# Perceiver block: the last five d2 weight pieces load as two column sides, with five pieces of the next step between their products

### What is the reference?

```python
x_norm = layer_norm(x, in_gamma, in_beta)
thought = x_norm[:, -1, :] @ agg_w + agg_b               # (B, 1024)
for _ in range(4):
    t = layer_norm(thought, pn_gamma, pn_beta)
    t = gelu(t @ d1_w + d1_b)                            # (B, 4096)
    thought = thought + (t @ d2_w + d2_b)                # (B, 1024)
broadcast = (thought @ bc_w + bc_b)[:, None, :]
gate = sigmoid(x @ gate_w + gate_b)
out = layer_norm(x + gate * broadcast, out_gamma, out_beta)
```

### What does the change do?

The five last d2 pieces (59 to 63) are stored with their columns sorted into two sides of 512, the first 128 columns of each quarter and the others. In step 0 all five first sides are loaded, then all five second sides. The first sides' products finish step 0's first half; pieces 0 to 4 of step 1 are multiplied next, and then the second sides of step 0. Later steps keep their order. The 13 streamed pieces are now 6, 10, 15, 19, 23, 28, 32, 36, 41, 45, 49, 54 and 58, so the five late ones and the five joined ones are resident. The ring loads of step 0 are no longer mixed with the gate's loads, and the ring loads of step 1 all follow the first landing of a second side.

```diff
-SPLIT = 5
-SPLIT_0 = 2
+LATE = 5
+JOIN = 5
+STREAM_FROM, STREAM_TO = 6, 58
...
-        streamed = [h for h in range(HALVES) if h * STREAMED % HALVES < STREAMED]
+        streamed = [STREAM_FROM + (2 * i * (STREAM_TO - STREAM_FROM) + STREAMED - 1) // (2 * STREAMED - 2) for i in range(STREAMED)]
         resident = [h for h in range(HALVES) if h not in streamed]
+        split_from = HALVES - 1 - LATE
...
+        late = range(split_from + 1, HALVES)
+        used_order = [(0, h) for h in range(split_from + 1)] + [(1, h) for h in range(JOIN)] + [(0, h) for h in late]
+        used_order += [(1, h) for h in range(JOIN, HALVES)]
+        used_order += [(step, h) for step in range(2, STEPS) for h in range(HALVES)]
...
             for k in range(KD):
                 sp.dma_start(gate_slot[k], gate_w[k]).then_inc(gate_in[k], 16)
-                if k % 2:
-                    load_through_ring(RING + k // 2)
             r = R_B
-            for turn in range(RING + KD // 2, STREAMED):
-                while r < RES and resident[r] < through_ring[turn][1]:
+            for turn in range(RING, STREAMED):
+                while resident[r] < through_ring[turn][1]:
                     load_resident(r)
                     r += 1
                 load_through_ring(turn)
-            for r in range(r, RES - HELD):
-                load_resident(r)
-            load_through_ring(STREAMED)
-            for r in range(RES - HELD, RES):
-                load_resident(r)
-            sp.wait_ge(res_in[(RES - HELD) % IN_FLIGHT], 16 * ((RES - HELD) // IN_FLIGHT + 1))
-
-            for turn in range(STREAMED + 1, ring_turn(LAST, streamed[RING])):
+            for side in range(2):
+                own = slice(side * BANK, (side + 1) * BANK)
+                for n, h in enumerate(late):
+                    r = RES - LATE + n
+                    if side == 0:
+                        if r in freed:
+                            sp.wait_ge(*freed[r])
+                        sp.wait_ge(res_in[r % IN_FLIGHT], 16 * (r // IN_FLIGHT))
+                    sp.dma_start(slots(r)[:, own], ffn_w[h][:, own]).then_inc(late_in[side][n], 16)
+            sp.wait_ge(late_in[1][0], 16)
+
+            for turn in range(STREAMED, ring_turn(LAST, streamed[RING])):
                 load_through_ring(turn)
...
             def d2_product(h, out, cols, start, stop):
 
                 i, at = h // PER % CHUNKS, h % PER
                 for n in range(QUARTERS):
+                    first = cols.start // P * BANK + n * P if h in late else n * W4 + cols.start
                     last = nc.tensor.matmul(out[32 * n:32 * n + NB, :], hidT[i][:, at, :],
-                                            piece_of(step, h)[:, n * W4 + cols.start:n * W4 + cols.stop], start=start, stop=stop)
+                                            piece_of(step, h)[:, first:first + cols.stop - cols.start], start=start, stop=stop)
                 return last
+
+            def late_products(step):
+
+                for h in late:
+                    if step == 0:
+                        pe.wait_ge(late_in[1][h - late.start], 16)
+                    d2_product(h, hid_bank(step, 0)[:, 0:P], slice(P, W4), h == late.start, h == HALVES - 1).then_inc(used, 1)
...
-                split_from = HALVES - 1 - (SPLIT if step else SPLIT_0)
                 for h in range(split_from):
+                    if step == 1 and h == JOIN:
+                        late_products(0)
                     wait_for(step, h)
...
-                for h in range(split_from + 1, HALVES):
-                    d2_product(h, hid_bank(step, 0)[:, 0:P], slice(P, W4), h == split_from + 1, h == HALVES - 1).then_inc(used, 1)
+                if step:
+                    late_products(step)
```

More of the change, by code:

```diff
@@ L125, in build @@
         STREAMED = HALVES - RES
-        streamed = [h for h in range(HALVES) if h * STREAMED % HALVES < STREAMED]
+        streamed = [STREAM_FROM + (2 * i * (STREAM_TO - STREAM_FROM) + STREAMED - 1) // (2 * STREAMED - 2) for i in range(STREAMED)]
         resident = [h for h in range(HALVES) if h not in streamed]
+        split_from = HALVES - 1 - LATE
+        assert resident[-LATE:] == list(range(split_from + 1, HALVES))
         def slots(first, count=1):
@@ L219, in build @@
         IN_FLIGHT = 16
-        HELD = 3
         res_in = [sem(f"res_in{r}") for r in range(IN_FLIGHT)]
@@ L224, in build @@
         bc_in = [sem(f"bc_in{q}") for q in range(KD)]
+        late_in = [[sem(f"late_in{side}_{n}") for n in range(LATE)] for side in range(2)]
         beta_in, gamma_in, out_done = sem("beta_in"), sem("gamma_in"), sem("out_done")
@@ L260, in build @@
         through_ring = [(step, h) for step in range(STEPS) for h in streamed]
+        late = range(split_from + 1, HALVES)
+        used_order = [(0, h) for h in range(split_from + 1)] + [(1, h) for h in range(JOIN)] + [(0, h) for h in late]
+        used_order += [(1, h) for h in range(JOIN, HALVES)]
+        used_order += [(step, h) for step in range(2, STEPS) for h in range(HALVES)]
         def used_to(step, h):
-            return step * HALVES + h + 1
+            return used_order.index((step, h)) + 1
         def ring_turn(step, h):
@@ L343, in _ @@
                 load_through_ring(turn)
-            for r in range(r, RES - HELD):
-                load_resident(r)
-            load_through_ring(STREAMED)
-            for r in range(RES - HELD, RES):
-                load_resident(r)
-            sp.wait_ge(res_in[(RES - HELD) % IN_FLIGHT], 16 * ((RES - HELD) // IN_FLIGHT + 1))
-            for turn in range(STREAMED + 1, ring_turn(LAST, streamed[RING])):
+            assert r == RES - LATE
+            for side in range(2):
[9 more added lines that the diff above has]
+            for turn in range(STREAMED, ring_turn(LAST, streamed[RING])):
                 load_through_ring(turn)
@@ L951, in wait_for @@
                     r = resident.index(h)
-                    pe.wait_ge(res_in[r % IN_FLIGHT], 16 * (r // IN_FLIGHT + 1))
+                    if h in late:
+                        pe.wait_ge(late_in[0][h - late.start], 16)
+                    else:
+                        pe.wait_ge(res_in[r % IN_FLIGHT], 16 * (r // IN_FLIGHT + 1))
             def d2_product(h, out, cols, start, stop):
@@ L1064 @@
     d2 = arr("L0_ffn_d2_w").reshape(QUARTERS, CHUNKS, -1, 32, d).transpose(1, 2, 0, 3, 4).reshape(-1, P, d)
+    tail = d2[-LATE:].reshape(LATE, P, QUARTERS, 2, -1).transpose(0, 1, 3, 2, 4).reshape(LATE, P, d)
     shared = {
@@ L1077 @@
         "agg_w": row_blocks(arr("L0_ffn_agg_w")),
-        "ffn_w": _np.concatenate([d1, d2], 0),
+        "ffn_w": _np.concatenate([d1, d2[:-LATE], tail], 0),
         "bc_w": row_blocks(arr("L0_ffn_bc_w")).transpose(1, 0, 2),
```

### Where does the old version spend its time?

The page is one execution under the profiler, slowest core; times in us unless marked ns, Lnnn a source line. Parts: engine busy times, 40 slices in busy tenths (PEclk is TensorE's granted clock), DMA queues, the critical chain, the costliest instruction groups (busy, mean ns, idle before and its releaser), DMA issues.

```text
span 280.8 us, 5565 instructions; the slowest of 8 cores (276.1 to 280.8 us)
## 1 busy us (share of the span) xinstructions
PE 235.3 (84%) x2486; PEld 124.9 (44%) x2486; DVE 70.3 (25%) x244; ACT 20.1 (7%) x38; POOL 22.1 (8%) x39
## 2 busy tenths in 40 slices
PE   6699848988955839999957766999999999999980
PEld 2699615436423212223302212248834883357840
DVE  3005671023654130200200000332033203320235
ACT  1105030000301000000000000000000000022002
POOL 7000003006000110000000000010001000120000
PEclk9898995989997788999975997999999999888885
DMA  6999999999999999999999996978878878999501
GB/s 193 319 289 351 334 318 351 338 335 338 330 334 320 329 346 320 338 331 345 327 340 310 353 327 215 283 222 242 247 235 270 250 232 254 306 326 330 202 0 75
DMA packets 20518, 80.77 MB, mean 288 GB/s; under 512 B 2680, under 2 KB 2824, under 8 KB 18448
## 3 DMA queue, kind: packets, MB, share of 16 engines
q1 hardware_dynamic: 20204, 80.43, 88.1%
q10 hardware_dynamic: 292, 0.01, 0.1%
HBM read 79.90 MB, written 0.52 MB: 286 GB/s over the span
## 4 chain that ended last, share of the span: by engine, by line
PE 61%; DMA 20%; DVE 13%; issue 2%; ACT 2%; POOL 1%; SPq 1%; DVEq 0%
PE ps L977 21%; PE ps L958 17%; DMA mem<-in_ffn_w_dram 14%; PE ps L857 6%; DMA mem<-in_theta_log_dram 5%; PE ps L939 4%; PE ps L914 3%; PE ps L871 1%; PE ps L880 1%; PE ps L828 1%; DMA mem<-in_x_dram 1%; PE ps L776 1%; PE ps L785 1%; DVE mem L606 1%; POOL mem L405 1%
## 5 line engine op out<-in xcount | busy, mean ns | idle before, releaser
L958 PE MATMUL ps<-mem 128*4 128x256 f32 (+1 forms) x1192 | 69.6, 374 | 11.6 <-DMA mem<-in_ffn_w_dram 11.6
L977 PE MATMUL ps<-mem 128*4 128x512 f32 (+1 forms) x512 | 62.9, 623 | 3.0 <-DVE mem L674 2.4
L958 PEld LDWEIGHTS ps<-mem 128*4 128x4 f32 x1192 | 44.2, 90 | 35.1 <-DMA mem<-in_ffn_w_dram 22.9
L977 PEld LDWEIGHTS ps<-mem 128*4 128x4 f32 (+1 forms) x512 | 18.2, 90 | 39.2 <-issue 37.9
L405 POOL TENSOR_TENSOR mem<-mem 128x4 f32<-128x4 f32 (+1 forms) x9 | 7.3, 813 | 198.3 <-DVE mem L661 151.0
L713 DVE STREAM_TRANSPOSE mem<-ps 128x128 f32<-128x128 f32 x12 | 3.8, 314 | 73.4 <-PE ps L958 73.1
L695 DVE STREAM_TRANSPOSE mem<-ps 128x256 f32<-128x256 f32 x16 | 7.2, 450 | 49.0 <-PE ps L977 48.8
L857 PE MATMUL ps<-mem 128*128 128x512 f32 x32 | 16.6, 683 | 0.8 <-DVE mem L609 0.8
L939 PE MATMUL ps<-mem 128*128 128x512 f32 x32 | 15.9, 618 | 0.0
L809 PE MATMUL ps<-mem 128*128 128x128 f32 x128 | 15.5, 288 | 0.0
L809 PEld LDWEIGHTS ps<-mem 128*128 128x128 f32 x128 | 15.5, 204 | 0.0
(11 more groups left out here) (152 smaller groups left out, 141.7 us busy)
## 6 DMA issues: line engine op xcount, KB each, us to landing
mem<-in_ffn_w_dram SPq DMA_DIRECT2D x103, 512.0 KB, 17.7
mem<-in_WqT_dram SPq DMA_DIRECT2D x4, 1024.0 KB, 16.1
mem<-in_WoT_dram SPq DMA_DIRECT2D x4, 1024.0 KB, 27.8
mem<-in_agg_w_dram SPq DMA_DIRECT2D x4, 1024.0 KB, 21.9
mem<-in_gate_w_dram SPq DMA_DIRECT2D x8, 512.0 KB, 14.0
mem<-in_bc_w_dram SPq DMA_DIRECT2D x8, 512.0 KB, 18.7
mem<-in_WkT_dram SPq DMA_DIRECT2D x1, 1024.0 KB, 8.3
mem<-in_WvT_dram SPq DMA_DIRECT2D x1, 1024.0 KB, 21.6
```

Source lines behind the costliest of these rows:

```text
L958: last = nc.tensor.matmul(out[32 * n:32 * n + NB, :], hidT[i][:, at, :], piece_of(step, h)[:, n * W4 + cols.start:n * W4 + cols.stop], sta ...
L977: last = nc.tensor.matmul(hid_bank(step, i)[32 * j:32 * j + through, :], tT[:, k, 0:through], piece_of(step, h)[:, j % 2 * H4:(j % 2 + 1) ...
```

### How fast was the old version?

| | |
|---|---|
| time, median of 3 runs | 280.78 us (280.62 to 281.99) |
| time of the profiled execution | 282.92 us |
| its span on the slowest core | 280.8 us |
| TensorE matmuls busy | 235.3 us (84%) |
| VectorE busy | 70.3 us (25%) |
| DMA | 80.77 MB, mean 288 GB/s |
| chain that ended last | PE 61%, DMA 20%, DVE 13% |

### What was predicted before the run?

Weight transfers were to bound the end of step 0, TensorE steps 1 to 3. Piece 5 starting at 171.6 instead of 178.9 gains 7.3 us; 1.0 taken back for piece 6 leaves 6.3: 274.5 us, range 272.3 to 277.8.

### Faster or slower?

Faster: a run takes 1.0% less time than it did.

The changed kernel takes 278.54 us (278.03 to 279.52), the kernel before 281.81 us (280.62 to 282.45) in the same series: a ratio of 0.9895, 95% interval 0.9868 to 0.9921. It is 3.3 us faster, about half of what was forecast, and outside the range. In many executions a pair of cores, or more, runs for 30 us or longer at a granted clock of 0.81 and the kernel takes some per cent longer, so ratios here are of the undisturbed executions wherever a chip gave any.

A forecast was written before the change was run, and what follows sets the result against it.

The forecast's parts named there:

- The first sides were to gate step 1: Hand-over from step 0: only the first column sides gate step 1, landing near 166.7 us, so it starts near 168.2.
- The direction: Whole kernel: faster by over 0.5%, chance 0.90; within 0.5%, 0.06; slower, 0.04.
- the starting point of the sum: End of step 0 in the kernel before: the last piece lands at 172.17 us, and step 1 starts at 176.66.
- The piece that no longer loads ahead: End of step 0: one streamed piece of step 1, 0.52 MB, no longer loads ahead; last bytes land 1.6 us earlier.
- TensorE would wait for piece 6: Step 1: piece 6, now first streamed, lands near 173 us, when wanted; 1.0 us of the gain is taken back.
- the load's late issue: Piece 6 of step 1: its load, issued behind the first second side, lands near 173 us instead of 172.1.
- the gain then carries unchanged to the end: Behind piece 6: later streamed pieces come every 1.6 us, wanted every 1.8 to 2.2, no further waits; 6.3 us less.
- The rival named in the prediction: Step 0: ring loads behind gate pieces and halved rows idle or slow queues; last side 177 or later, 282 us; slower, 0.04.
- Halved rows: Late transfers of step 0: part of the way to 282 us, their halved rows leaving the queues idle or slow.
- The join: Start of step 1: five pieces at 0.44 us each fill 2.2 us of the time in which the second sides land.

The follow-up runs named there:

- half sides: Changed kernel with half of each second side left out of its loads, products kept: 1.0011 with all cores at 0.81, 0.9834 on a third chip.

### Why was the prediction wrong?

The main cause of the measured outcome: step 1 no longer waits for step 0's last weights. It starts on the first column sides, and its first piece is done at 172.58 us in place of 177.64 (median of the cores), 5.1 us earlier. From there to the end of piece 6 TensorE has more to do than before, the second sides' products, 1.1 us on a core without any wait (3.7 us in place of 2.6), and the weights that must follow still come at the pace of the queues; at piece 6 only 2.7 us are left. The kernel went from 281.81 to 278.54 us, a ratio of 0.9895. With the sides kept and no piece of step 1 between their products the ratio was 0.9934; with the streamed pieces moved but no sides it was 1.0087, and with the order of the ring loads changed as well 1.0116 (on a chip where TensorE ran at 0.81), slower than before. So without the sides there was no gain. The sides were not run without the moved pieces, so that they alone would do it is not shown.

- **What was right.** The first sides were to gate step 1, and they do: 1.4 us behind the last first side, at 169.73 us on one core, TensorE is in step 1. The direction was right too.
- **The step that failed is the starting point of the sum.** The prediction took 172.17 us as the landing of step 0's last piece in the kernel before. That was the last landing for which TensorE stood still. Two more pieces landed behind it while TensorE worked; the last was issued at 157.1 us and took 17.6 us, so 174.7. Every instant derived from it was 2.5 us too early: 2.5 of the 6.3 us were not there to be gained.
- **The piece that no longer loads ahead was worth 0.6 us, not 1.6.** The last side landed at 174.13 us where 174.71 less 1.6 gives 173.1. On the core that landed it last, at 176.1 us, the queues were busy only 0.79 of the time from 120 to 127 us; on the core that landed it first, at 173.3, 0.99. In another run, on a chip that granted full clock there, it landed at 173.07. That a ring slot freed late causes the loss is not shown: with the gate's products moved behind the ring pieces the queues stayed full and the last side was no earlier.
- **The two together account for piece 6.** The forecast was first sides landing at 166.7 us, piece 6's load near 173 and 6.3 us gained; they landed at 170.12 and 176.38, and 2.7 us were gained. Of the missing 3.6 us about 2.5 are the starting point and 1.0 the late sides. That TensorE would wait for piece 6 came true on two of eight cores, 0.7 and 2.0 us. The reason given, the load's late issue, was not what set its landing: issued 5.4 us earlier on one core, it landed at 176.68 in place of 176.70. It waits for the bytes ahead of it.
- **That the gain then carries unchanged to the end was wrong in both directions.** From piece 6 to step 2 the kernel before takes 25.5 us and the changed one 26.8 in the median, and the clock is most of that. Cores 4 to 6, which kept full clock, took 25.5 to 25.8 us; cores 0 to 3, at 0.81 for about 6 us from 186 or 188 us on, and core 7, at 0.50 from 179 to 182 us behind its wait, took 26.7 to 27.4. So 1.3 us were left at step 3. In a second profiled execution of the changed kernel, on another chip and without that stretch at 0.81, step 3's first piece was done at 230.97 us, 2.9 us ahead of the kernel before (good to about 1 us, as the chips differ). From there to the end the changed kernel takes 42.1 us in place of 44.5, or of 44.0 without the two cores of before that were at 0.81 from 238 to 274 us. The last bc_w load lands 31.6 to 33.4 us behind step 3's first piece before and 29.4 to 31.8 after. Both kernels with the new placement and no sides have the shorter end too, 42.1 and 42.9 us, so it goes with the placement, not with the sides. The second execution of the changed kernel had 42.7, and one with the ring loads issued earlier 43.4, so the size of this part is open. Why the last 17 loads come sooner was not isolated.
- **That the whole gain of 3.3 us is near the 2.7 us at piece 6 is chance.** In the profiled execution less than half of the latter reached step 3, and the end made up for it.
- **The rival named in the prediction existed, smaller.** Ring loads behind the gate's loads were to leave queues idle and give 282 us. Queues did idle, but not by that order alone: with the ring loads put back between the gate's, the share of the queues from 108 to 115 us fell to 0.60 on one core and the last side landed at 175.4 us. The later streamed pieces are common to both. Halved rows cost little if anything: the ten sides land 0.77 us apart (median over the cores of each one's mean), 0.26 MB each, which is 340 GB/s.
- **The join was overrated.** Five pieces of step 1 are 2.2 us of TensorE time, but without them between the sides the kernel lost at most about 1 us (0.9934 against 0.9895): piece 6 was done 0.5 us later in the median, since with the five pieces in front TensorE comes to the second sides and to piece 6 early and waits for them on some cores.

### What carries over to other kernels?

A wait in the chain ends at the last landing for which the engine stood still, which need not be the last landing: add each late load's issue and its own time to landing before a gain is reckoned from it. When a hand-over is moved ahead of the data behind it, follow the bytes, and the products moved behind it, on to the next piece that streams; here 5.1 us at the first piece behind the hand-over were 2.7 us at the seventh. When streamed pieces move later in a pass, look at which use frees the slot of each next load, since the issuing queue stops there with everything behind it.

### What was not expected of the hardware?

- Moving work away from TensorE went with a long slow stretch. With the eight gate products ten pieces later it was busy 2.34 of 7 us from 120 to 127 us on one core, at a granted clock of 0.50, its level of 1.2 GHz, and from about 132 to 285 us four cores had 0.81; their spans were 292 us where the other four took 275. All four timed executions took 294 to 296 us, and none of 28 executions of other kernels on that chip took over 288. The other four cores had the same gap and went back to full clock, so what picks the cores, and whether the gap is the cause, is not shown.
- The 0.81 stretches come on pairs of neighbouring cores: 6 and 7 before (238 to 274 us), 4 and 5 with the placement alone (111 to 176 us), 2 to 5 with the gate later. On one chip whole runs had them on all eight. The Trainium skill, page "TensorE: Matmul & The Clock Gate", section "Seeing it yourself", tells of a limiter that takes the whole die to 13/16 of the clock. The 0.81 of these rows agrees with that level; that it takes a whole die does not hold here, where cores 6 and 7 had it before while 4 and 5 of the same die had full clock until 268 us. Why it set in on some pairs and not on others no run here shows.
- A slower TensorE can slow the queues in step 0 by way of the ring. With the later streamed pieces and TensorE at 0.81 their share fell to 0.41 from 127 to 135 us on one core, 149 GB/s; the changed kernel, with the same pieces streamed and at full clock there, moved 315 on one core of another chip. With half sides and all cores at 0.81 the share there was 0.54 to 1.00.
